# Score-maxima products of 512 columns issued as two products of 256 columns each

**Trace summary.** How to read it: one execution, slowest core, us unless ns; L and a number is a source line. 1 busy time by engine, 2 the same in 40 slices (tenths; PEclk the granted TensorE clock), 3 DMA queues, 4 the chain that set the end, 5 groups by cost and what they waited for, 6 DMA issues and landing times.

```text
span 183.4 us, 5613 instructions; the slowest of 8 cores (177.4 to 183.4 us)
## 1 busy us (share of the span) xinstructions
PE 165.2 (90%) x2466; PEld 129.6 (71%) x2466; DVE 127.6 (70%) x267; ACT 85.6 (47%) x150; POOL 41.5 (23%) x66
## 2 busy tenths in 40 slices
PE   6859878799999999949999999999888899699994
PEld 4638645657877877645756769888776788588893
DVE  5894899778998765734589999998117347766231
ACT  2182998524323663841545455877840323234310
POOL 7764292223100002200000750102801010210000
PEclk9988999579999999996999999999999999999999
DMA  5991007060000000093000000000000000000001
GB/s 154 221 337 43 0 0 232 0 232 0 0 4 0 0 4 4 3 365 154 4 0 4 4 5 4 4 7 4 4 0 0 4 0 0 0 0 4 0 0 57
DMA packets 6103, 8.50 MB, mean 46 GB/s; under 512 B 448, under 2 KB 5568, under 8 KB 5824
## 3 DMA queue, kind: packets, MB, share of 16 engines
q1 hardware_dynamic: 5120, 7.34, 12.3%
q10 hardware_dynamic: 960, 0.81, 1.5%
HBM read 7.89 MB, written 0.26 MB: 44 GB/s over the span
## 4 chain that ended last, share of the span: by engine, by line
PE 73%; DVE 19%; issue 3%; ACT 3%; POOL 1%; DVEq 0%; POOLq 0%
PE banks L674 12%; PE banks L566 10%; PE banks L594 8%; PE banks L514 7%; PE banks L530 7%; DVE mx L886 5%; PE banks L501 5%; PE banks L701 5%; PE banks L575 3%; DVE stats L862 2%; PE banks L618 2%; PE banks L469 2%; PE banks L690 2%; PE banks L536 2%; PE banks L477 2%
## 5 line engine op out<-in xcount | busy, mean ns | idle before, releaser
L886 DVE TENSOR_REDUCE mx<-banks 128x2 f32<-128x1024 f32 x40 | 48.0, 1220 | 12.2 <-PE banks L530 6.7
L776 ACT ACTIVATE probs<-banks 128x960 f32<-128x960 f32 (+2 forms) x40 | 33.8, 896 | 22.2 <-PE banks L575 22.2
L674 PE MATMUL banks<-ug,oxT 128*128 128x512 f32 x96 | 24.3, 399 | 0.5 <-DVE oxT L994 0.5
L566 PE MATMUL banks<-qsp,khi 32*128 32x256 f32 (+7 forms) x384 | 23.3, 306 | 0.1
L530 PE MATMUL banks<-khi,qm 32*128 32x512 f32 x80 | 18.7, 504 | 2.6 <-DVE mx L886 2.4
L594 PE MATMUL banks<-probs,v_aug 128*17 128x128 f32 (+7 forms) x768 | 18.6, 242 | 2.4 <-issue 2.3
L674 PEld LDWEIGHTS banks<-ug,oxT 128*128 128x128 f32 x96 | 17.2, 188 | 4.1 <-DVE oxT L994 0.7
L566 PEld LDWEIGHTS banks<-qsp,khi 32*128 32x128 f32 x384 | 16.6, 189 | 4.5 <-issue 2.2
L401 POOL TENSOR_TENSOR ug<-ug_raw,ug 128x512 fp32r<-128x512 f32 x8 | 11.0, 1401 | 35.8 <-DVE ug L936 35.8
L396 POOL TENSOR_TENSOR klo<-k,khi 128x512 fp32r<-128x512 f32 x8 | 10.2, 1277 | 39.3 <-ACT k L751 39.3
L594 PEld LDWEIGHTS banks<-probs,v_aug 128*17 128x17 f32 x768 | 15.2, 97 | 4.2 <-issue 2.9
(11 more groups left out here) (133 smaller groups left out, 289.7 us busy)
## 6 DMA issues: line engine op xcount, KB each, us to landing
ug_raw<-w_ugT SPq DMA_DIRECT2D x2, 1024.0 KB, 9.1
xin<-x SPq DMA_DIRECT2D x3, 512.0 KB, 12.1
dn_raw<-w_dnT SPq DMA_DIRECT2D x1, 1024.0 KB, 7.0
xin<-x SPq DMA_DIRECT2D x2, 256.0 KB, 7.0
gate_row<-gate_rows SPq DMA_DIRECT2D x1, 512.0 KB, 4.1
w_raw<-w_q ACTq DMA_DIRECT2D x1, 256.0 KB, 4.6
resid<-x_own SPq DMA_DIRECT2D x1, 256.0 KB, 4.0
w_raw<-w_k ACTq DMA_DIRECT2D x1, 256.0 KB, 8.4
```

The source lines that it names most:

```text
L566: nc.tensor.matmul(bank(o, r)[:, at:at + RH * nq], (khi, klo)[a][rows, g, keys_of], qsp[c][rows, g, :, q0:P * t + P], start=(step == 0), s ...
L674: last = nc.tensor.matmul(bankU[:, 2 * (use % 2) + which, :], own(b, t)[:, k, :], ug[a][:, k, at:at + CH], start=(i == 0), stop=(i == len( ...
L776: nc.scalar.activation(probs[:, n % PROB_SLOTS, 2 * p:2 * p + 2, 0:width], score_pair(n, p)[:, :, 0:width], ACT.Exp, scale=DH ** -0.5).the ...
L886: nc.vector.reduce_max(mx[:, g, c, 2 * h:2 * h + 2, p], maxima_pair(o), AX.X).then_inc(sem("max"), 1)
```

**Old kernel.**

| what | value |
|---|---|
| time, median of 3 runs (lowest to highest) | 186.43 us (185.74 to 188.83) |
| time of the profiled execution | 185.49 us |
| its span, slowest core | 183.4 us |
| spans of the 8 cores | 177.4 to 183.4 us |
| TensorE busy, matmuls | 165.2 us (90%), x2466 |
| VectorE busy | 127.6 us (70%), x267 |
| ScalarE busy | 85.6 us (47%), x150 |
| share of TensorE in the chain that ended last | 73% |
| share of VectorE in it | 19% |

**Computes.**

```python
def _L0_attn_a_ref(x, w_q, w_k, w_v, w_o):
    q, k, v = split_heads(x @ w_q), split_heads(x @ w_k), split_heads(x @ w_v)
    scores = jnp.einsum('bhqd,bhkd->bhqk', q, k) * scale
    scores = jnp.where(causal, scores, -jnp.inf)
    probs = jax.nn.softmax(scores, axis=-1)
    attn = jnp.einsum('bhqk,bhkd->bhqd', probs, v)
    return attn.transpose(0, 2, 1, 3).reshape(b, s, D_MODEL) @ w_o
```

**Change tried.** Each product of 512 columns in a maxima step is issued as two products of 256 columns, with the same stationary operand, into the left and the right half of its bank. The halves are the outer loop, so the order is: left half of both row groups, then right half of both. The mask products, the waits and the signals stay as they are.

```diff
-                    for r in range(2 * h, 2 * h + 2):
-                        rows = slice(P // R * r, P // R * r + P // R)
-                        last = nc.tensor.matmul(bank(o, r % 2), qm[rows, g, c, :, :].rearrange("p h q -> p (h q)"), khi[rows, g, CH * p:CH * p + CH],
-                                                start=True, stop=(p < c), skip_group_check=True)
+                    for half in (slice(0, CH // 2), slice(CH // 2, CH)):
+                        for r in range(2 * h, 2 * h + 2):
+                            rows = slice(P // R * r, P // R * r + P // R)
+                            last = nc.tensor.matmul(bank(o, r % 2)[:, half], qm[rows, g, c, :, :].rearrange("p h q -> p (h q)"),
+                                                    khi[rows, g, CH * p + half.start:CH * p + half.stop], start=True, stop=(p < c), skip_group_check=True)
```

**After the run.** Run time went up by 3.3%.

The changed kernel took 191.8 us (median of 6 runs, 190.73 to 198.8) against 187.63 us for the kernel before (6 runs, 184.26 to 190.27). The ratio, changed to before, is 1.0333, 95% interval 1.0248 to 1.0418: slower by 3.3%.

A forecast was written before the change was run, and what follows sets the result against it. TensorE was taken as the bound from 40 to 60 us, VectorE close behind. Nothing removed, streaming unchanged, extra issue 0 to 1.2 us, likeliest 0.5, gave 186.9 us, no real change; range 184.8 to 190.3, within 2% at 0.83.

The forecast's parts named there:

- The reading that TensorE sets the end there: From 40 to 60 us TensorE is busy 9.97 of each 10 us, so a pair's gain or loss counts almost in full.
- The step that two rounds of 256 columns on two row groups cost what one of 512 does: Maxima pairs: two rounds of 0.135 us are again 0.27 us, if a group's next weights load while it streams.
- The allowance for 80 more issues: Issue cost of the added products in the maxima pairs: 0 to 30 ns a pair, 40 pairs, 0 to 1.2 us, likeliest 0.5.
- the 2.3 us issue gap of TensorE at 79 us: TensorE's gap at 79 us may fall elsewhere once the instruction stream is longer; a smaller risk either way, given no price.
- smaller risks either way: Two unpriced risks, faster or slower: the clock dips, and where TensorE's 2.3 us issue gap at 79 us falls.
- the clock dips: Drops in the clock, listed as a smaller risk either way, with no place or size given.
- The prediction's way to slower: Exposed fp32 weight reload, 181 ns in each of 40 pairs: 7.2 us, about 5.3 on the chain, 191.7 us; slower overall 0.13.

**Why the prediction was wrong.**

**The main cause.** The split lengthens TensorE's instruction stream by 112 instructions ahead of the point that releases 2.25 MB of weight transfers. The stream comes in transfers of 16 KB, one for every 256 matmuls and weight loads, and one of them is now due inside that burst: it started 2.9 to 5.4 us behind the place in the stream where it was due (256 instructions behind that of the transfer ahead of it, which had started within 0.3 us). The 256 instructions that have to last until it has come are now the densest of this stretch; core 0 ran them in 2.35 us, where the block at the same place of the stream took 7.1 us before. So TensorE stands without instructions for 3.0 to 5.2 us near 80 us on all eight cores, where six had under 0.5 us before, and its clock falls to half around the gap. On one core the stretch around it took 8.1 us longer, 3.5 of them the gap. With as many instructions added in the warm-up and no product split, the kernel took 190.8 against 186.3 us (ratio 1.0255), and stopped at the same instruction of its stream. With the products split and 144 further warm-up instructions, so that the shift is a whole transfer, it took 186.5 us (ratio 1.0052, interval 0.9945 to 1.0160). The change itself had 1.0333.

**What held.** The reading that TensorE sets the end there: of the 8.1 us that core 0 lost in the stretch, which it had begun 1.4 us earlier, 6.2 us show in its span. The step that two rounds of 256 columns on two row groups cost what one of 512 does, with the reloads hidden: 0.43 us a pair before and after, each between the same key products. The Trainium skill, page "TensorE: Matmul & The Clock Gate", section "Part 3: Packing small matmuls — row/col tiling", says that matmuls on different tiles of the array run concurrently, and the traces agree: 0.43 us for a pair that would stream 0.54 us in a row. The allowance for 80 more issues, 0 to 1.2 us, isn't contradicted: split, and nearly free of the gap, the kernel is within the interval of no difference, which reaches to 1.6% (3 us) and so can't size it more closely.

**The step that failed.** The prediction named the 2.3 us issue gap of TensorE at 79 us: where it falls in a longer instruction stream was one of its "smaller risks either way", with no price, and it had no term in the sum. That term, put at nothing, measured 8.1 us in the stretch near 80 us on core 0, whose span grew by 6.2 us. It should have been the first rival. The profile before already had what was needed: TensorE idle for 2.3 us with nothing that releases it, a queue of 19 instruction transfers, and full DMA slices at the same time (365 GB/s). The profile's page shows the slowest core alone; six of the other seven had 0.5 us or less, so there was room for the gap to spread, and the change gave it to all. Nor did the prediction join the gap with the clock dips, the other small risk on its list: the half clock behind the gap, which the same core showed before (0.83 mean from 80 to 90 us), more than doubles the price (8.1 us for a gap of 3.5).

**The rival that had the right time.** The prediction's way to slower, an exposed weight load of 181 ns in each pair, came to 191.7 us, and the measured 191.8 us agrees by luck. It is not the cause: a pair took 0.43 us before and after, and the time came and went with warm-up instructions that touch no maxima product. The range ended at 190.3 us and so left the true outcome out.

**What stays open.** Why the late transfer starts late, whether it is asked for late or stands in a queue, no trace here shows. The Trainium skill, page "DMA: Bandwidth & Descriptors", section "Queues, rings and completion order", says that each DMA engine takes turns between its queue rows a packet at a time. That fits with one thing here: the instruction transfer landed within the burst (between 80 and 82 us, with the weights still moving to 82.7 us), and so didn't wait for its end. Core 7 of the kernel before doesn't fit the burst as the whole cause: its transfer was 3.4 us late as well, though the first weights moved only 1.8 us behind the place where it was due. With the 2 MB moved behind the place of the gap, a gap of 0.6 to 1.1 us stayed; the transfer then started 0.5 to 1.1 us behind its place and was of use 2.3 to 2.7 us later, 2.9 to 3.5 us in all, against the 2.35 us that a block of 256 instructions lasts there. So most of this remainder needs no burst; what the 0.25 MB left ahead of it adds wasn't separated. Two of the runs speak for the split products' own cost less clearly than the others: with the weight transfers in eight paced pieces, the changed kernel took 192.1 and the one before 187.6 us, but gaps of 0.9 to 2.4 us with half clock behind them stayed in the first alone.

**What to carry to other kernels.**

When a change adds or removes instructions on an engine with a long unrolled stream, look where its instruction transfers fall against bulk DMA, and read that engine's "issue" gaps on every core, not only on the one on the page. A change of 1 to 5% with every row of the changed lines unmoved is a reason to test the position: pad an idle stretch with as many instructions, in the old kernel and in the new one, and see whether the time follows the padding or the change. Ask also how long one transfer's worth of instructions lasts at each place: here 7.1 us of work covered a transfer that was 4.8 us late, and 2.35 us of work did not. A large prefetch with slack (in the kernel before, on core 0, the weights landed by 86.9 us and were first read at 93.4 us) may then be better released in a stretch where the engine runs few, long instructions; here that was tried in one place only, and took the loss from 3.3% to 1.4%.

**What was not expected of the hardware.**

- An instruction transfer of 16 KB came late enough under a burst of 2.25 MB to stop TensorE for 3.0 to 5.8 us; with no more than 0.25 MB of it ahead, the stop was 0.6 to 1.1 us.
- TensorE stopped behind its 1947th matmul or weight load in the changed kernel, with the padding alone, and with the weight transfers paced or moved, on all eight cores of each; in the kernel before behind the 1691st, 256 earlier.
- A stop of 3.0 to 5.8 us went with half clock on every core, for 3 to 10 us, although TensorE was busy 100% of the window from 84 to 92 us, behind a stop that ended at 82.95 us, on core 0 of the changed kernel. With the 2 MB moved, a stop of 0.6 to 1.1 us was followed by it on five of eight cores. With the split and the longer padding one of four cores with a stop of 0.8 to 1.1 us had it, and core 6 of the kernel before had 3.4 us of it from 78.7 us behind a stop of only 0.4 us, so the link is not shown for short stops.
- 112 instructions of padding, with the same columns in all, cost 2.5% of the time; 144 more on top of the split took back nearly all of 3.3%.
